# Two-layer graph network: the node stage reordered, its scores computed beside each direction's weights, and three stage borders rearranged

**Trace summary.** How to read it: one execution, slowest core, us unless ns; L and a number is a source line. 1 busy time by engine, 2 the same in 40 slices (tenths; PEclk the granted TensorE clock), 3 DMA queues, 4 the chain that set the end, 5 groups by cost and what they waited for, 6 DMA issues and landing times. The chain is left out here.

```text
span 6015.5 us, 95828 instructions
## 1 busy us (share of the span) xinstructions
PE 5145.4 (86%) x23609; PEld 3302.0 (55%) x23609; DVE 3980.9 (66%) x8994; ACT 1977.4 (33%) x7014; POOL 2703.0 (45%) x2796
## 2 busy tenths in 40 slices
PE   7999996999999869898989588888888888888897
PEld 3444443555555446565656366666666666666654
DVE  3776776444444444444444698898989989989943
ACT  6211110000000013333333254554545545545534
POOL 0000005777777720000000577777777777777700
PEclk9999998999999989999999799989998989989998
DMA  3222225777777751111111355555555555555713
GB/s 113 93 86 84 84 84 172 210 210 209 209 209 209 205 102 43 50 44 48 43 49 39 88 137 136 136 138 137 137 135 138 138 138 137 138 135 138 137 50 137
DMA packets 314468, 740.91 MB, mean 123 GB/s; under 512 B 63020, under 2 KB 136508, under 8 KB 307708
## 3 DMA queue, kind: packets, MB, share of 16 engines
q0 software_dynamic: 163168, 497.60, 31.2%
q1 hardware_dynamic: 109180, 135.70, 8.5%
q10 hardware_dynamic: 41760, 103.38, 4.4%
HBM read 630.45 MB, written 105.98 MB: 122 GB/s over the span
## 5 line engine op out<-in xcount | busy, mean ns | idle before, releaser
L1117 POOL DMA_INDIRECT rowsE<-gat_rows,stageE x1856 | 1795.0, 967 | 581.2 <-issue 487.9
L656 POOL DMA_INDIRECT rowsB<-rel_rows,stageB x926 | 903.8, 976 | 1252.2 <-ACT stageB L643 948.1
L735 PE MATMUL p_sumB<-rowsB,hotB 128*128 128x512 f32 x1852 | 1018.3, 638 | 169.5 <-DMA rowsB<-rel_rows,stageB 124.7
L1304 PE MATMUL p_sE<-rowsE,hotE 128*128 128x260 f32 x3712 | 993.6, 427 | 0.0
L1176 ACT ACTIVATE rowsE<-rowsE,weightE 128x65 f32<-128x65 f32 x3712 | 915.2, 335 | 6.1 <-issue 1.2
L558 PE MATMUL p_oA<-acc,hTA 128*128 128x512 f32 x1960 | 855.5, 594 | 0.0
L1304 PEld LDWEIGHTS p_sE<-rowsE,hotE 128*128 128x128 f32 x3712 | 769.3, 213 | 135.0
L720 DVE TENSOR_TENSOR acc<-acc,p_sumB 128x513 f32 x463 | 319.3, 690 | 667.0 <-PE p_sumB L736 665.9
L1322 PE MATMUL p_eE<-ident,rowsE 128*8 128x128 f32 x3712 | 502.6, 295 | 280.4 <-DMA rowsE<-gat_rows,stageE 279.5
L558 PEld LDWEIGHTS p_oA<-acc,hTA 128*128 128x128 f32 x1960 | 367.8, 191 | 436.4 <-issue 436.4
L736 PEld LDWEIGHTS p_sumB<-ones,hotB 128*128 128x128 f32 x1852 | 354.3, 191 | 447.4 <-issue 447.4
(11 more groups left out here) (197 smaller groups left out, 6312.5 us busy)
## 6 DMA issues: line engine op xcount, KB each, us to landing
placeE<-local_rows SPq DMA_DIRECT2D x464, 128.0 KB
rel_rows<-acc ACTq DMA_DIRECT2D x49, 1024.0 KB, 3.9
rowsE<-gat_rows,stageE POOLq DMA_INDIRECT x1856
rowsB<-rel_rows,stageB POOLq DMA_INDIRECT x926, 3.7
gat_rows<-tableC ACTq DMA_DIRECT2D x98, 134.0 KB, 2.0
xinA<-in_x SPq DMA_DIRECT2D x49, 256.0 KB, 2.6
base_rows<-acc ACTq DMA_DIRECT2D x49, 256.0 KB, 4.2
xinC<-in_x SPq DMA_DIRECT2D x49, 256.0 KB, 3.5
```

Source lines behind the costliest of these rows:

```text
L656: nc.gpsimd.indirect_dma_start(out=rows[u][j][:], out_offset=None, in_=g["rel_rows"], in_offset=bass.IndirectOffsetOnAxis(ap=stage[:, u, j ...
L735: T.matmul(p_sum[:, v, 0:D], hot[:, v, j], rows[u][j][:], start=(j == 0), stop=(j == SG - 1))
L1117: nc.gpsimd.indirect_dma_start(out=rows[u5][:, t], out_offset=None, in_=g["gat_rows"], in_offset=bass.IndirectOffsetOnAxis(ap=stage[:, u5, ...
L1304: m = T.matmul(p_s[:, i, 0:TW], hot[:, v, i * SG + j], rows[w][:, i * SG + j, 0:TW], start=(j == 0), stop=(j == SG - 1))
```

**Old kernel.**

| | us |
|---|---|
| measured, median of three | 6009.27 (6003.82 to 6011.12) |
| profiled execution, its span | 6017.2, 6015.5 |
| TensorE busy | 5145.4 (86%) |
| VectorE busy | 3980.9 (66%) |
| ScalarE busy | 1977.4 (33%) |
| GpSimd busy | 2703.0 (45%) |
| mean granted TensorE clock, 2600 to 3300 us | 0.96 |

**Task.**

```python
N, E, D = 6250, 106250, 512
h = relu(layernorm(x))
# layer 0: relational graph convolution, 4 relations, and a feed-forward block
h_all = einsum('nd,rdf->nrf', h, rel_W) + rel_b
agg = segment_sum(h_all[src, edge_type], dst) / max(degree, 1)
x1 = layernorm(h + h @ self_W + self_b + agg) * ln1_w + ln1_b
f = gelu(x1 @ W1 + b1) @ W2 + b2                 # 512 -> 1024 -> 512
x = x + layernorm(x1 + f) * ln2_w + ln2_b
# layer 1: graph attention in both directions, 4 heads of 64 columns each
h = relu(layernorm(x))
for W, att_src, att_dst, (s, t) in forward, backward:
    g = einsum('nd,dhc->nhc', h, W)
    a_s, a_d = sum(g * att_src, -1), sum(g * att_dst, -1)
    e = leaky_relu(a_s[s] + a_d[t])              # softmax of e over the edges of t
    out = segment_sum(alpha * g[s], t) + bias
x = x + relu(batchnorm(concat(fwd, bwd) @ W_fuse + b_fuse))
```

**Change tried.** In the node stage the attention weights of each direction get eight more columns (the weights times the two attention vectors), so that one product of 264 columns for each direction takes the place of one product of 512 and one of 16. VectorE's score copies move behind the two norms of block k-2, and ScalarE's table stores behind the Gelu. The first stage loads and norms block 0 ahead of the edge lists, and adds the identity to the self weights in step 1. The sums of the second stage are cleared by copies out of PSUM, one half by VectorE and the rest by ScalarE. The index arithmetic on the edge lists is spread over the first 52 steps of the second stage, one operation a step, and the part that `gat_scores` did moves there too.

```diff
-def run_steps(eng, total, unroll, lag, step):
+def run_steps(eng, total, unroll, lag, step, least=0):
...
-    lead = 1 + (lag + unroll - 1) // unroll
+    lead = max(least, 1 + (lag + unroll - 1) // unroll)
...
-            for i, name in enumerate(("src", "dst", "edge_type_4")):
-                sp.dma_start(edge[:, i], a[name]).then_inc(s_edge, 16)
-
             def load(k):
                 if k >= 2:
                     sp.wait_ge(s_h, k - 1)
                 sp.dma_start(xin[:, k % 2], x_rows(a["x"], k)).then_inc(s_x[k % 2], 16)
 
             load(0)
+            for i, name in enumerate(("src", "dst", "edge_type_4")):
+                sp.dma_start(edge[:, i], a[name]).then_inc(s_edge, 16)
             load(1)
...
+            norm(0)
             dve.wait_ge(s_edge, 48)
...
-            for i in range(R + 1):
-                dve.wait_ge(s_w[i], 16)
-            for c in range(KD):
-                own = w[:, c, R * D + c * P:R * D + (c + 1) * P]
-                V.tensor_tensor(own, own, ident[:], ALU.add).then_inc(s_self, 1)
-            dve.wait_ge(s_bias, 32)
...
+                    if i == 0 and 0 < k < NB:
+                        norm(k)
+                    if i == 0 and k == 1:
+                        dve.wait_ge(s_w[R], 16)
+                        for c in range(KD):
+                            own = w[:, c, R * D + c * P:R * D + (c + 1) * P]
+                            V.tensor_tensor(own, own, ident[:], ALU.add).then_inc(s_self, 1)
+                        dve.wait_ge(s_bias, 32)
...
-            count(BURST)
...
-                    count(PER_STEP)
...
+                    count(PER_STEP)
...
+                if isinstance(k, int) and k == RING - 1:
+                    act.wait_ge(s_zeroed, 1)
+                    nc.scalar.copy(half(1), p_zero[:, 1].unsqueeze(1).broadcast_to([P, HALF // 512, 512])).then_inc(s_clear, 1)
+                    nc.scalar.copy(acc[:, 2 * HALF:NB * W1], p_zero[:, 1, 0:1].broadcast_to([P, REST])).then_inc(s_clear, 1)
...
-            V.memset(acc[:, 0:NB * W1], 0.0).then_inc(s_add, 1)
+            V.memset(p_zero[:], 0.0).then_inc(s_zeroed, 1)
+            dve.wait_ge(s_zeroed, 1)
+            V.tensor_copy(half(0), p_zero[:, 0].unsqueeze(1).broadcast_to([P, HALF // 512, 512])).then_inc(s_add, 1)
...
+                d, n = (k - 8) // 8, (k - 8) % 8
+                if 0 <= d < 2:
+                    bits = in_order[:, d].bitcast(I32)
+                    if n == 0:
+                        link(V.tensor_scalar(part_int[:], bits, KEY_AT, P - 1, ALU.logical_shift_right, ALU.bitwise_and))
+                    if n == 1:
+                        link(V.tensor_copy(place[:], part_int[:]))
...
+                d, n = (k - 36) // 6, (k - 36) % 6
+                if 0 <= d < 2:
+                    recs, scratch, mark, node = g["recs"][:, d].bitcast(I32), part_int[:, 0:NTILE_UP], place[:, 0:NTILE_UP], g["node_local"][:, d]
+                    if n == 0:
...
-            run_steps(dve, NG, RING, 1, step)
+            run_steps(dve, NG, RING, 1, step, 13)
...
-                    link(V.tensor_tensor(prod, wg[:, c], att[:, i], ALU.mult))
-                    link(V.tensor_reduce(wa[:, c, i], prod.rearrange("p (h c) -> p h c", c=C), AX.X, ALU.add))
+                    link(V.tensor_tensor(prod.rearrange("p (d f) -> p d f", d=2), wg[:, c, :, 0:H * C],
+                                         att[:, i].rearrange("p (d f) -> p d f", d=2), ALU.mult))
+                    at = H * C + i * H
+                    link(V.tensor_reduce(wg[:, c, :, at:at + H], prod.rearrange("p (d h c) -> p d h c", d=2, c=C), AX.X, ALU.add))
...
-                if live(k - 3, NB):
-                    q, v = k - 3, (u - 3) % 2
-                    dve.wait_ge(s_g, q + 1)
-                    if reused(q, 2):
-                        dve.wait_ge(s_tab[v], 16 * (q - v))
-                    for d in range(2):
-                        V.tensor_copy(table[:, v, d, TW + d * H:TW + (d + 1) * H], p_a[:, d * H:(d + 1) * H]).then_inc(s_score, 1)
-                    V.tensor_copy(g["aD"][:, :, bass.ds(q, 1), :],
-                                  p_a[:, 2 * H:4 * H].rearrange("p (d o h) -> p d o h", d=2, o=1)).then_inc(s_score, 1)
...
                     norm(z[:, v], 2, q, s_mv3, s_sd3, own_b, 9)
+                if live(k - 3, NB):
+                    q, v = k - 3, (u - 3) % 2
+                    dve.wait_ge(s_tabled, 2 * q + 2)
+                    if reused(q, 2):
+                        dve.wait_ge(s_tab[v], 16 * (q - v))
+                    for d in range(2):
+                        V.tensor_copy(table[:, v, d, TW + d * H:TW + (d + 1) * H], p_g[:, d, H * C:H * C + H]).then_inc(s_score, 1)
+                    V.tensor_copy(g["aD"][:, :, bass.ds(q, 1), :], p_g[:, :, H * C + H:HG].unsqueeze(2)).then_inc(s_score, 1)
...
-                    act.wait_ge(s_tabled, 2 * q + 2)
-                    act.wait_ge(s_score, 3 * q + 3)
-                    for d in range(2):
-                        act.dma_start(g["gat_rows"][bass.ds(q * P + d * NPAD, P)], table[:, v, d]).then_inc(s_tab[v], 16)
...
                                      ACT.Gelu, bias=b1[:, m:m + 1]).then_inc(s_hid, 1)
+                if live(k - 3, NB):
+                    q, v = k - 3, (u - 3) % 2
+                    act.wait_ge(s_tabled, 2 * q + 2)
+                    act.wait_ge(s_score, 3 * q + 3)
+                    for d in range(2):
+                        act.dma_start(g["gat_rows"][bass.ds(q * P + d * NPAD, P)], table[:, v, d]).then_inc(s_tab[v], 16)
                 if live(k - 2, NB):
                     q = k - 2
                     act.wait_ge(s_t3, q + 1)
...
-                        T.matmul(p_g[:], n3T[:, c * P:(c + 1) * P], wg[:, c], start=(c == 0), stop=(c == KD - 1))
-                    for c in range(KD):
-                        i = T.matmul(p_a[:, 0:W16], n3T[:, c * P:(c + 1) * P], wa[:, c].rearrange("p i h -> p (i h)"),
-                                     start=(c == 0), stop=(c == KD - 1))
+                        for d in range(2):
+                            i = T.matmul(p_g[:, d, 0:HG], n3T[:, c * P:(c + 1) * P], wg[:, c, d], start=(c == 0), stop=(c == KD - 1))
...
-            for d in range(2):
-                unpack(V, link, bits[:, d], scratch[:], flag[:], bits[:, d], False, d * NPAD, g["local"][:, d])
```

More of the change, by code:

```diff
@@ L62 @@
 NEVER = -3.0e38
-def run_steps(eng, total, unroll, lag, step):
-    lead = 1 + (lag + unroll - 1) // unroll
+HG = H * C + 2 * H
+def run_steps(eng, total, unroll, lag, step, least=0):
+    lead = max(least, 1 + (lag + unroll - 1) // unroll)
     for k in range(lead * unroll):
@@ L131, in program @@
         ident = sb(whole, "ident", [P, P])
-        ones = sb(whole, "ones", [P, P])
-        ones_last = sb(whole, "ones_last", [P, P])
         iota_row = sb(whole, "iota_row", [P, P])
@@ L142, in program @@
             acc = sb(sums, "acc", [P, NB * 2 * TW])
+            node_room = sb(sums, "node_room", [P, COLS])
+            node_local = node_room[:].bitcast(BF16)[:, 0:2 * NTILE_UP].rearrange("p (d c) -> p d c", d=2)
             with ExitStack() as layer0:
@@ L145, in program @@
                 w2 = sb(layer0, "w2C", [P, KF, D])
-                wg = sb(layer0, "wgC", [P, KD, D])
+                wg = sb(layer0, "wgC", [P, KD, 2, HG])
                 (s_node_w,) = sems(layer0, "node_w")
                 with ExitStack() as tables:
+                    ones = sb(tables, "ones", [P, P])
                     rel_idx = sb(tables, "rel_idx", [P, NTILE], I32)
@@ L155, in program @@
             with ExitStack() as attention:
-                local = sb(attention, "local", [P, 2, NTILE_UP])
                 parts = sb(attention, "parts", [P, 2, NB, PARTS, 2 * H], BF16)
@@ L207, in sort_and_project @@
     ident, ones, iota_row, eps_col = g["ident"], g["ones"], g["iota_row"], g["eps_col"]
-    ones_last, group_block, part_col, in_order = g["ones_last"], g["group_block"], g["part_col"], g["in_order"]
+    group_block, part_col, in_order = g["group_block"], g["part_col"], g["in_order"]
     recs, rel_idx, local, room = g["recs"], g["rel_idx"], g["local"], g["acc"]
@@ L218, in sort_and_project @@
         edge = sb(ctx, "edge", [P, 3, EC], I32)
-        scratch = sb(ctx, "scratchA", [P, NTILE_UP], I32)
+        scratch = g["node_room"][:, 0:NTILE_UP].bitcast(I32)
         flag = sb(ctx, "flagA", [P, NTILE_UP])
@@ L258, in sort_and_project @@
         s_rel_out, s_base_out = [s_rel0, s_rel1], [s_out0, s_out1]
-        NCONST = 9
-        FIRST, PER_STEP, BURST = [6, 12], 9, 10
+        NCONST = 8
+        FIRST, PER_STEP = [6, 12], 12
         units = sort_units()
@@ L299, in _ @@
                 G.memset(runs[:, d, 0, EC:COLS], LAST_KEY).then_inc(s_const, 1)
-            G.affine_select(out=ones_last[:], in_=ones[:], compare_op=ALU.is_ge, fill=0.0, base=LAST - 1,
-                            pattern=[[0, P]], channel_multiplier=-1).then_inc(s_const, 1)
         @block.sync
         def _(sp):
```

(98 more changed lines are left out.)

**Outcome.** Change in run time: -4.3%.

The changed kernel takes 5750.28 us (5744.67 to 5751.9) against 6008.51 us before: ratio 0.9569, 95% interval 0.9553 to 0.9586, 258 us less. The profiled executions have spans of 6015.5 and 5747.7 us.

The account below looks back on a forecast made before the run. TensorE's waits for VectorE's late chain were taken to lengthen the node stage's 23.1 us a block. 3.8 x 49 = 186 us plus borders of 18, 9 and 14 made 227 us less: 5780 us, between 5725 and 5850.

Parts of the forecast that it names:

- The main cause: Node stage: VectorE starts the third norm's chain only after the score copies; TensorE's gaps of 2.33 us a block would close.
- the second product's slow matmuls: Node stage: without gaps ahead, 0.508 us a matmul would fall to the third product's 0.450, saving 0.93 us a block.
- Two halves of 264 columns: Node stage, third product and scores: two halves cost about 3.75 us by columns, 0.86 less than before.
- The discount for the loop through VectorE and ScalarE: Node stage: that loop then is nearly as long as TensorE's, so 3.8 us a block counted instead of 4.1.
- The three terms: Node stage, per block: closed gaps 2.33 us, faster second product 0.93, two halves of 264 columns 0.86; together 4.1.
- The borders: Outside the node stage's steps: sums' clearing with earlier gathers 18 us, spread unpacking 9, earlier start of TensorE 14.
- The earlier start: First stage: norming block 0 ahead of the edges should bring TensorE's start, near 41 us, forward by some 14.
- The clearing: Border into the gather stage: 21.01 us holds up one-hot tiles and gathers; split, about 12 remains, some 18 us with earlier gathers.
- The shorter border to the edge stage: Ahead of the edge stage: unpacking fills a ten-microsecond slice with TensorE idle; spread over the gather stage it gives 9 us.
- The strongest way to the other side: Node stage: late stores and copies lengthen the ScalarE and VectorE loop past 23.1 us by 5 a block: about 6030 us.

**Why the prediction was right.**

The forecast was 5780 us, 5725 to 5850; measured were 5750.28 us.

**The main cause: VectorE's norms started one product too late, and TensorE waited for them in every block.** The copies of the attention scores stood ahead of the second norm and waited for the third product, though the norm needs only the second. One step of the kernel before (start, us, engine, line) shows it: the second product (L989) ends at 2804.85 + 8.83 = 2813.68 us, the norm's first operation (L875) starts at 2818.49.

```profile
2804.85 8.83 PE L989 MATMUL p_fC<-w2C,hidC 128*128 128x512 f32 x16 [0.59 <-ACT hidC L930]
...
2813.51 3.60 PE L998 MATMUL p_gC<-wgC,n3TC 128*128 128x512 f32 x8
...
2817.76 7.39 PE L965 MATMUL p_uC<-yTC,w1C 128*128 128x128 f32 x64
...
2818.49 0.69 DVE L875 TENSOR_TENSOR zC<-p_fC,row_b 128x512 f32<-128x512 f32 x1
```

With VectorE's copies behind the norms and ScalarE's stores behind the Gelu, and nothing else changed, the kernel took 5822.43 us against 6004.47: 182 of the whole change's 258 us. The idle time ahead of the transposes and of the second product, 2.33 us a block, went to zero in that run. With the stores alone moved the time was 6004.14 us, so it is VectorE's order that counts; the copies alone could not be moved, since each of the two engines would have waited for the other.

**The gaps also cost the clock, as forecast, but more than was counted.** The prediction put the second product's slow matmuls down to the gaps ahead of it and took 0.93 us a block for that. With the order alone changed, their mean fell from 667 to 592 ns and the product from 8.13 to 7.03 us: 1.10 us. The estimate took the pace to be gained from the third product, 0.450 us a matmul; without gaps the second product's own is 7.03 / 16 = 0.439. The windows of the kernel before show the clock around one gap (length, busy time of PE, PEld, DVE, ACT, POOL, granted clock, DMA share, GB/s):

```profile
2795.00:2799.80 4.80, 4.80 (x45) 4.80 (x44) 4.13 (x9) 0.83 (x3) 0.00 (x0) 1.00 0.13 45
2799.80:2804.80 5.00, 2.72 (x23) 2.29 (x21) 3.54 (x10) 2.76 (x5) 0.00 (x0) 1.00 0.49 169
2804.80:2809.20 4.40, 4.35 (x6) 1.83 (x7) 0.29 (x2) 4.34 (x11) 0.00 (x0) 0.61 0.00 0
2809.20:2817.80 8.60, 8.60 (x28) 4.27 (x26) 2.25 (x5) 0.00 (x0) 0.00 (x0) 1.00 0.00 0
```

TensorE is busy for 2.72 of 5.00 us in the second stretch, and in the third, though busy again, it has 0.61 of full speed: most of that stretch at 1.2 GHz, not 2.4. Part of the price of this gap comes after it. The Trainium skill (TensorE: Matmul & The Clock Gate, Part 1: The HAM clock gate) says that the array's clock depends on how busy it has been recently; 0.61 behind the gap and 1.00 in the stage without gaps agree.

**The third product saved a little less than forecast.** Two halves of 264 columns in place of 512 and 16 were to save 0.86 us a block. From its start to the start of the next product it took 2817.76 - 2813.51 = 4.25 us in the step shown above, and 3.56 (2514.98 to 2518.54) in a step of the changed kernel, so 0.69. The columns are as many as before; what went is the time of the eight short matmuls, 0.96 us a block or 0.12 each for 16 columns, where one of 264 in the changed kernel takes 3.73 / 16 = 0.23. The forecast counted the two groups' times one after the other, though a product starts before the last matmul of the one ahead has ended. Alone in the kernel before the new product saved 36 us (5968.77 against 6004.47; 0.69 x 49 = 34), with the gaps still there at 2.44 us a block. The two parts of the node stage together, with the old borders, gave 5786.54 us: 182 and 36 add to the 218 measured.

**The discount for the loop through VectorE and ScalarE was not needed, and it is the step that was off.** The prediction took the sum of 4.1 us a block down to 3.8, since that loop seemed nearly as long as TensorE's step. In the changed kernel, 2300 to 3050 us, TensorE has no idle time, and VectorE still waits for the second product, 1.4 us a block (us in total, times, longest):

```profile
DVE zC L900 <- PE p_fC L1024: 55.3, 40, 1.6
```

The three terms came to 2.33 + 1.10 + 0.69 = 4.12 us a block, as forecast; that the second was 0.17 too small and the third 0.17 too large is luck. The stage gave more, 211 us or 4.40 a step from the first block's first product to the last's. The 0.28 left over are probably the products' ends: in a step of the changed kernel the first product starts at 2518.54 us and lasts 7.31, and the transposes behind it start at 2525.68, 0.17 before its end; two gaps were closed in each step. That is argued from these numbers, not shown. Behind the last first product, where the last blocks drain, the stage was another 8 us shorter. In all the node stage was worth 218 us where 186 were forecast, which is all of the 30 us between forecast and time.

**The borders, 41 us forecast, were worth 36 to 40.** The earlier start gave 13 us at the end of the first stage (14 forecast); the first product began 16 us earlier, and 3 were lost again in the stage. The clearing gave 15: with one memset put back into the changed kernel it took 5765.25 us (18 forecast). The mechanism was given as the delay of one-hot tiles and gathers alike. With VectorE clearing everything by copies out of PSUM, gathers free, it still took 5761.86 us, so the one-hot tiles are most of it, 12 of the 15 us; the other 3 lie within the spread. The shorter border to the edge stage gave 7.2 us by the trace (9 forecast): the twelve unpacking operations are gone, but VectorE then waits 1.95 us for a small load that they had covered. The gather stage was 6.4 us shorter from first to last product, but the edge stage, which is the same code, differs by 5.0 us between the same two traces, so this may be chance; neither the earlier start nor the spread index arithmetic was tried alone.

**The strongest way to the other side did not come.** Late copies and stores were to lengthen the loop past the old 23.1 us by 5 us a block, giving about 6030 us. With copies and stores both late and nothing else changed, the step from one block's first product to the next's fell from 23.02 to 19.37 us; the stores moved alone cost nothing (ratio 1.0001, 0.9991 to 1.0011). The price was also not worked out rightly: 5 x 49 = 245 us on the old step, less the borders' 41, would be about 6210 us; 6030 comes only from setting the 245 against all 227 us of the forecast, which holds the node stage's gain as well.

**What to carry to other kernels.**

In a software pipeline, an in-order engine that takes a small side job ahead of the chain that others wait for makes the chain as late as that job's last input: put the job behind the chain, and move on the other engines what would then wait for it. Count a gap on TensorE with the slow matmuls that follow it; here 2.33 us of gaps a block cost at least 3.43, and closing them gave 182 us over 49 blocks, 3.7 each. And merging a product of few columns into a wide one saves what its short matmuls cost beyond their columns, here 0.69 us a block, but no gap, as long as the chain that sets the gap still starts at their end.

**What the runs showed that was not expected.**

A memset of 25137 columns on VectorE held the first gather for 26.51 us, in the kernel before as in the changed kernel with the memset put back; beside copies out of PSUM into the same tile the gather took 1.12 us. The Trainium skill (SBUF — State Buffer, SBUF: two separate sides) says that VectorE operations in a mode that uses two ports keep GpSimd from writing its gathers' descriptors for as long as they last; the 26.51 us look like such a hold, but no run here shows in which mode the memset ran. Nor is it the memset alone: in the edge stage of the changed kernel two memsets of 8494 columns follow each other, the first with a gather of 6.74 us beside it, the second with gathers of 0.95, in the timeline:

```profile
3104.82 7.14 DVE L1262 MEMSET acc<- 128x8494 f32 x1 [1.72 <-issue]
...
3106.30 6.74 POOL L1145 DMA_INDIRECT rowsE<-gat_rows,stageE  x1 [0.30 <-issue]
3111.88 0.36 DVE L1227 TENSOR_SCALAR hotTE<-placeE,part_col 128x1024 bf16<-128x1024 bf16 x1
...
3113.96 7.14 DVE L1262 MEMSET acc<- 128x8494 f32 x1 [1.72 <-issue]
3114.60 0.95 POOL L1145 DMA_INDIRECT rowsE<-gat_rows,stageE  x1 [0.30 <-issue]
```

What differs is the operation behind the memset on VectorE. Behind the first, as behind the large memset at the border, stands one that goes from SBUF to SBUF (L1227; the one-hot tile at the border), and the held gather ends about 1.1 us after the memset. Behind the second stands one on PSUM that waits for ScalarE and starts at 3121.68 us, 0.6 after the memset. So it may be the next operation, already waiting, that holds GpSimd; no run tried it.

The memset's record is also shorter than the hold: 21.01 us, with 5.18 us of "issue" ahead of it. The two together are 26.19 us, close to the gather's 26.51, so the memset seems to have run through the "issue" time as well; that is argued from these rows, not shown.
